# Row sums of the hidden block issued ahead of the next block's products, in a 4-bit gated feed-forward layer

## The edit

The deferred ones-products, cast and store of block f-1 are issued ahead of the products of block f, no longer behind them. On VectorE and ScalarE their place in the order stays as it was; on TensorE it changes.

```diff
@@ -1329,6 +1329,9 @@
         else:
             b_g, b_u = [bank[4], bank[5]], [bank[6], bank[7]]
 
+        if "g_pend_H" in c:
+            c.pop("g_pend_H")()
+
         @p.on("tensor")
         def _(t, f=f, ws=ws, dq_tgt=dq_tgt, b_g=b_g, b_u=b_u, X_done=X_done,
               ev_prev2=c.get(f"g_ev_slot{f % 2}", 0), es_prev2=c.get(f"g_es_slot{f % 2}", 0),
@@ -1349,9 +1352,6 @@
         c[f"g_mm_slot{f % 2}"] = cht.v
         mm_tgt = cht.v
         hb = hst[f % 2]
-
-        if "g_pend_H" in c:
-            c.pop("g_pend_H")()
 
         if f + 1 < NFT:
             emit_gu_dequant(f + 1)
```

## The computation

```python
x = hidden_states                                        # (4, 2048, 4096)
x = layernorm(x + attn(x, Wq, Wk, Wv, Wo))
w_gate = (unpack_int4(gq) - unpack_int4(gz)) * gs        # (4096, 11008), groups of 128 rows
w_up   = (unpack_int4(uq) - unpack_int4(uz)) * us
h      = silu(x @ w_gate) * (x @ w_up)
w_down = (unpack_int4(dq) - unpack_int4(dz)) * ds        # (11008, 4096)
x = layernorm(x + h @ w_down)
```

## Where the time went without the edit

| what | value |
|---|---|
| time, median of 2 | 11344.45 us (11338.38 to 11350.52) |
| the profiled execution: its time, span | 11255.84 us, 11254.3 us |
| spans of the 8 cores | 11192.2 to 11254.3 us |
| mean granted TensorE clock of a core | 0.755 or 0.756 |
| PE busy | 6549.8 us, 58% |
| DVE busy | 3732.8 us, 33% |
| ACT busy | 722.7 us, 6% |
| products of gate and up | 2602.6 us busy, 11008 of them; 1434.1 us idle before them, released by VectorE's `gws` |

### One profiled run, no edit

One profiled execution on the slowest core, in us unless ns is written; L12 is line 12 of the kernel. 1 busy time (PEld: TensorE's weight loads), 2 busy tenths in 40 slices (PEclk: granted clock), 3 DMA queues, 4 the chain that ended last, 5 costly groups with the idle time before them and its releaser, 6 DMA issues.

```text
span 11254.3 us, 80534 instructions; the slowest of 8 cores (11192.2 to 11254.3 us)
## 1 busy us (share of the span) xinstructions
PE 6549.8 (58%) x27852; PEld 2855.5 (25%) x27852; DVE 3732.8 (33%) x5730; ACT 722.7 (6%) x1397; POOL 194.3 (2%) x265
## 2 busy tenths in 40 slices
PE   3877772333335853666666666666665444447951
PEld 1333332111112321222222222222222111113420
DVE  4144422344442036333333333333333222220024
ACT  0100011010100000000000000000000000000000
POOL 0000000000000100000000000000000000000000
PEclk9969985555556975888888888888887677778975
DMA  2544330000003843000000000000001766665433
GB/s 91 90 113 85 72 73 26 27 14 27 14 27 35 84 96 95 17 20 20 18 19 20 20 20 17 20 20 20 17 20 40 159 145 141 145 143 178 158 113 101
DMA packets 424994, 719.44 MB, mean 64 GB/s; under 512 B 219949, under 2 KB 350894, under 8 KB 403668
## 3 DMA queue, kind: packets, MB, share of 16 engines
q0 software_dynamic: 208368, 204.49, 13.5%
q1 hardware_dynamic: 204826, 384.80, 10.3%
q10 hardware_dynamic: 11404, 124.99, 3.2%
HBM read 701.91 MB, written 201.13 MB: 80 GB/s over the span
## 4 chain that ended last, share of the span: by engine, by line
PE 43%; DVE 28%; DMA 17%; issue 6%; ACT 3%; DVEq 1%; SPq 1%; another core or an unknown queue 1%; ACTq 0%; POOLq 0%
PE bank L168 43%; DMA dpk<-dq_t 8%; DVE gws L168 7%; DVE gnib L168 4%; DVE dwd L168 3%; DMA sq_sp<-rstage 2%; DVE swz L168 2%; DMA ln2dl<-dn_sp 1%; DVE ghrow L168 1%; DVE pstage L168 1%; DMA gs_sp<-gstage 1%; DVEq L167 1%; DMA sk<-sk_sp 1%; DVE ln2stat L168 1%; DVE ln1stat L168 1%
## 5 line engine op out<-in xcount | busy, mean ns | idle before, releaser
L168 PE MATMUL bank<-xT_ln,gws 128*128 128x512 bf16 x11008 | 2602.6, 398 | 1434.1 <-DVE gws L168 1434.1
L168 PEld LDWEIGHTS bank<-xT_ln,gws 128*128 128x128 bf16 x11008 | 1090.5, 101 | 2878.7 <-issue 1758.0
L168 PE MATMUL bank<-dh,dwd 128*128 128x512 bf16 x5504 | 1269.7, 394 | 859.1 <-DVE dwd L168 814.0
L168 PE MATMUL bank<-wsl,xT 128*128 128x512 bf16 x4096 | 958.8, 397 | 284.5 <-DVE rstage L168 208.7
L168 PEld LDWEIGHTS bank<-dh,dwd 128*128 128x128 bf16 x5504 | 552.8, 101 | 1571.6 <-issue 970.6
L168 DVE CAST ghrow<-bank 1x512 bf16<-1x512 f32 x172 | 116.7, 679 | 2485.7 <-PE bank L168 2476.8
L168 DVE TENSOR_TENSOR gws<-gnib,gss 128x4096 bf16<-128x4096 int16 x172 | 761.2, 4425 | 18.2 <-DVE gnib L168 0.5
L168 PEld LDWEIGHTS bank<-wsl,xT 128*128 128x128 bf16 x4096 | 410.7, 101 | 832.2 <-issue 402.5
L168 DVE TENSOR_SCALAR dwd<-dpk 128x2752 int16<-128x2752 int16 x128 | 177.4, 1386 | 1047.8 <-DMA dpk<-dq_t 1037.6
L168 PE MATMUL bank<-oT,cwsl 128*128 128x512 bf16 x2048 | 448.6, 380 | 70.8 <-ACT wo_st L168 49.4
L168 DVE TENSOR_SCALAR gnib<-gpk 128x1024 int16<-128x1024 int16 x688 | 427.7, 622 | 74.1 <-DVE gnib L168 1.8
(11 more groups left out here) (122 smaller groups left out, 4261.0 us busy)
## 6 DMA issues: line engine op xcount, KB each, us to landing
dsrd<-dsr POOLq DMA_DIRECT2D x32, 2752.0 KB, 30.6
wd_sp<-dwd ACTq DMA_DIRECT2D x32, 2752.0 KB, 18.7
dwd<-wd_sp SPq DMA_DIRECT2D x32, 2752.0 KB, 11.5
wsl<-wq_il POOLq DMA_DIRECT2D x8, 4096.0 KB, 27.9
cwsl<-wo POOLq DMA_DIRECT2D x32, 1024.0 KB, 15.3
gpk<-gq_t SPq DMA_DIRECT2D x86, 256.0 KB, 2.8
gpk<-uq_t SPq DMA_DIRECT2D x86, 256.0 KB, 3.0
h_sp<-ghst SPq DMA_DIRECT2D x86, 256.0 KB, 2.0
```

The source lines that it names most:

```text
L168: ins = getattr(h, name)(*a, **k)
```

## A guess before measuring

TensorE and VectorE taking turns bound the gate and up stage; the period becomes 30.8 + 8.65 = 39.4 us, 8.8 less, over 85 periods 750 us, so 11344 becomes about 10600 us, range 10500 to 10700.

## On the chip

The kernel now needs 6.3% less time.

The changed kernel is faster. The ratio of its times to those of the kernel before is 0.9365 with a 95% interval of 0.931 to 0.942; on the 11344.45 us given for before that is 10624 us.

A forecast was written before the change was run, and what follows sets the result against it.

The forecast's parts named there:

- taking turns: Gate and up stage: TensorE fills 30.8 us of a 48.2 us period, then waits while VectorE unpacks for about 15 us.
- the unpacking of the next block's weights run beside the products: Gate and up stage: some 16.5 us of cast and unpacking run beside 30.8 us of products.
- 8.8 us less in each period: Gate and up stage: period falls to 39.4 us, 8.8 us less; over 85 periods 750 us.
- the activation would become the new wait: Between blocks on TensorE: activation 4.2 us, multiplications 3.1, three handovers of 0.25; with 0.6 of ones-products, 8.65 us.
- The new period: Gate and up stage, one block: 30.8 us of TensorE's blocks plus 8.65 us of path, 39.4 us.
- The two small products: Ones-products ahead of each block on TensorE: 0.6 us, with some tenths more at the slow clock left at zero net.
- the range: Whole kernel: 10500 to 10700 us, to hold 8 times in 10.
- the block's own products: TensorE in each block: 30.8 us, including a slow first group of 8.54 us for 32 products.
- The period of before: Gate and up stage before the change: 48.2 us, from ones-products at 5020.68 to the next at 5068.88.
- the periods gained: Gate and up stage: 85 periods each shorten by 8.8 us, 750 us in all.
- What the prediction feared most: TensorE at half clock: four 14 us groups, period some 66 us, kernel about 12800; unlikely, slower by over 2% 0.02.

## Looking back

### Why the prediction was right

The change moves two small products, with which a block's columns are summed, ahead of the next block's products on TensorE. The prediction said: the gate and up stage is bound by two engines, TensorE and VectorE, taking turns; the move lets the unpacking of the next block's weights run beside the products; the price is that each block waits for the activation of the one before; 8.8 us less in each period, and 10600 us in all. Measured are a ratio of 0.9365 (0.931 to 0.942), which is 10624 us on the 11344.45 us of before, and 8.59 us less per period.

**The main cause** is what VectorE was held at. In the kernel before, VectorE stood idle at the cast of the row sums while the packed weights of the next block lay ready (in one block they are issued by 5041.95, the median time to land is 3.0 us, and the cast ends at 5071.18). The cast waited for the two small products, and those stood behind 30.8 us of others. About 15 us of unpacking began only when TensorE had nothing left to do, and TensorE then waited 16.9 us in each block, 1434.1 us in all. With the two small products issued first, the cast is released at the start of a block, and the unpacking is over 13 us before TensorE needs it: the 1434.1 us became 16.8, and the new wait for the activation is 672.0 us.

With TensorE's order left as before, and only the cast moved behind the unpacking in VectorE's order, the period fell from 48.51 to 32.93 us and the kernel to a ratio of 0.880. That shows that the held unpacking was the cost, and not the place of the two products on TensorE.

The Trainium skill, "Trainium Architecture — The Big Picture", in "What this means for kernel authors", says that the engines are independent and that work on one blocks another only through a semaphore. The trace agrees: VectorE spent 2476.8 us of the kernel before in 86 waits of the cast for TensorE's products, and an unpacking stood behind 84 of them, whose own waits are only for its packed weights, its scales and the products of the block two before it, long done.

```profile
L168 DVE CAST ghrow<-bank 1x512 bf16<-1x512 f32 x172 | 116.7, 679 | 2485.7 <-PE bank L168 2476.8
```

A part of each wait would have passed anyway. With only the cast moved, the unpacking began 4.33 us after VectorE was done with the multiplications, most likely when its packed weights, issued behind them at 5518.39, had landed; the other 24 us or so were the cast's alone.

**That the activation would become the new wait** was right. The prediction put 8.05 us between the last product and the two small ones: activation 4.2, multiplications 3.1, three handovers of 0.25. The trace of after has 7.78 us, and 7.81 in the mean (672.0 / 86). With the six activations done twice the changed kernel's pause rose to 12.04 us and its stage by 378.9 us; in the kernel before, the same doubling left the period at 48.57 us, beside 48.51. A cost of the same size was free in one order and paid in full in the other.

**That the two products must wait there** follows from TensorE's queue. With them moved behind the first of the block's four groups, the pause was 0.45 us and the period 30.40 us. The Trainium skill, "TensorE: Matmul & The Clock Gate", in "Step-by-step: what each phase is for", says that "The MATMULs themselves stay in program order". The trace agrees: the next block's weights were ready at 5020.34 and the block ahead was done at 5033.88, yet its products started only at 5042.60, right behind the small ones at 5041.65.

**The sizes that were a little off.** 730.5 us came off the stage where 750 were forecast. The new period was forecast at 39.4 us and is 39.92. The two small products take 0.95 us from their start to the next product, and not 0.6: they now come first after a pause and run at the slower clock (granted 0.50 from 5041.60 to 5044.50); the prediction named this and left it to the range. The pause is 7.81 us and not 8.05. The rest of the period, the block's own products, is 31.16 us and not 30.8, since the first 32 products after the pause take 8.84 us in the mean, where the one block that was read had 8.54.

The period of before was taken from that one block as well, 48.2 us, where the mean of the 84 periods with a pause is 48.74. So both periods were read half a microsecond short, and in the difference the two errors cancelled. In part this had to be so, as the same 8.54 us stood in both; the rest is luck. Last, the periods gained are 84 and not 85: block 1 did not wait for its weights before, as its unpacking ran beside block 0, and it got the new pause all the same. Its period grew by 9.9 us (29.3 to 39.2); the 84 others lost 8.82 us each, 740.5 us together.

**The clock** gave nothing back to speak of. The granted clock of the stage rose from 0.82 to 0.89, but that is mostly less idle time at half speed: in the kernel before it was 0.58 in the pause from 5021.30 to 5038.10, and 1.00 while products ran from 5043 to 5068. The products' busy time fell by only 13.5 us, from 2602.6 to 2589.1. What the prediction feared most, half the clock for most of a block once TensorE is denser, did not occur: three of the four groups of a block still took 7.08 us of products each, and in the densest variant, at a period of 30.40 us, the granted clock of the stage was 1.00.

### What to carry to other kernels

Where two engines are each half busy and idle in turns, look at the first instruction that the idle engine is held at, and ask whether the large work behind it needs that wait; here a 1.46 us cast held back 15 us of unpacking. A small follow-up of the last tile belongs behind some of the next tile's work on the engine that makes it, and behind the large independent work on the engine that consumes it: put first in a queue it hands its own wait to everything behind. Here each of the two moves was run alone (30.40 and 32.93 us a period); both together were not. Before a cost is called on or off the path, it should be doubled in place: the same 4.2 us was free in one order and cost 4.26 us a block in the other.

### What the runs showed of the hardware that was not expected

Even a short pause can be followed by a slow start, and the same pause is not always. With only VectorE's order changed, TensorE paused 84 times for nearly always 1.96 us (165.9 us in all). In 55 of these blocks the first group of 32 products then ran slow, as a rule in 8.75 us; in the other 29 it took 7.07 us, like the groups that follow it at 2.4 GHz. Two such blocks:

```profile
5378.97 7.07 PE L168 MATMUL bank<-xT_ln,gws 128*128 128x512 bf16 x32 [1.96 <-DVE ghrow L168]
...
5410.83 8.75 PE L168 MATMUL bank<-xT_ln,gws 128*128 128x512 bf16 x32 [1.96 <-DVE ghrow L168]
```

In both pauses the granted clock was 1.00. It stayed 1.00 over the first 3 us of the fast group (5378.97 to 5382.00) and was 0.56 over the first 3 us of the slow one (5410.83 to 5414.00): the clock fell only when products ran again. After 0.45 us (the small products behind the first group) the group that followed took 7.08 us, with 31 of its products recorded, and the clock of the stage was 1.00. After 7.78 us the first group took 7.64 to 9.59 us, 8.84 in the mean, and after 16.84 us 8.14 to 10.02 us, 9.04 in the mean.

So the last 2 us of a pause cost nearly as much again in the clock. Between the periods of 32.93 and 30.40 us lie 2.53 us: about 1.5 us is idle time (1.96 against 0.45), and about 1.1 us is the first group, 8.18 us in the mean against 7.08.
